# Rows shared by neighbouring groups of edges: merged once at the end instead of carried from group to group

## What was changed

A group's window now has 121 nodes: its first node and the 120 after it. The sums of nodes 1 to 120 are stored to `agg` as before; the sum of node 0, the first row, goes by a transfer of its own into row `g` of a tile `shared` in SBUF. No group waits for the sums of another, and the carry matmuls are gone. After the last store the shared rows are merged: a matmul with the matrix `same_base` (groups by groups, 1 where two groups begin with the same node) adds the rows of one node, an indirect gather reads what `agg` holds for these nodes, VectorE adds the two, and an indirect scatter writes the result back. The tests that choose between this stage and the general one use 120 in place of 127 and 128.

```diff
+REACH = 120
+COLS = REACH + 1
...
+                sp.dma_start(t["agg"][0:1, :], zeros[0:1, :]).then_inc(s_ztab, 16)
...
-                            sp.dma_start(keep["node_col"][:, :], t["node_no"][0:1, :].rearrange("o p -> p o")
+                        with nc.allow_non_contiguous_dma(reason="one column of first nodes"):
+                            sp.dma_start(keep["base_col"][:, :], t["dst"][0:1, :, 0:1].rearrange("o g j -> g (o j)")
                                          ).then_inc(s_nodes, 16)
...
-                        chain(nc.vector.tensor_scalar(spread[:, at:at + 1], spread[:, at:at + 1], -float(P - 1), None,
+                        chain(nc.vector.tensor_scalar(spread[:, at:at + 1], spread[:, at:at + 1], -float(REACH), None,
...
-        member = sb("member", [P, M, GROUP, P])
-        memberT = sb("memberT", [P, T, GROUP, P], BF16)
+        member = sb("member", [P, M, GROUP, COLS])
+        memberT = sb("memberT", [COLS, T, GROUP, P], BF16)
...
-        summed = sb("summed", [P, Q, ROW])
-        carried = sb("carried", [P, GROUPS - 1])
+        summed = sb("summed", [COLS, Q, ROW])
+        shared = sb("shared", [GROUPS, ROW])
+        shared_before = sb("shared_before", [GROUPS, ROW])
+        base_col = sb("base_col_f", [GROUPS, 1])
+        same_base = sb("same_base", [GROUPS, GROUPS])
...
                 def store(g):
                     base = base_of(g)
                     if g >= 1:
-                        sp.wait_ge(s_put[(g - 1) % Q], 16 * ((g - 1) // Q + 1))
+                        sp.wait_ge(s_put[(g - 1) % Q], 32 * ((g - 1) // Q + 1))
                     sp.wait_ge(d["evac"], g + 1)
-                    sp.dma_start(t["agg"][bass.ds(base, P), :], summed[:, g % Q, :]).then_inc(s_put[g % Q], 16)
+                    sp.dma_start(t["agg"][1:, :][bass.ds(base, REACH), :], summed[1:COLS, g % Q, :]
+                                 ).then_inc(s_put[g % Q], 16)
+                    sp.dma_start(shared[g:g + 1, :], summed[0:1, g % Q, :]).then_inc(s_put[g % Q], 16)
...
                     gather_group(pool, t, keep, g, None if g < S else (
                         lambda j: wait_alone(pool, d["sums"], (g - S) * GROUP + j + 1, s_pool_on)))
+                at_bases = bass.IndirectOffsetOnAxis(ap=keep["base_col"][:, :], axis=0)
+                pool.wait_ge(s_put[(GROUPS - 1) % Q], 32 * ((GROUPS - 1) // Q + 1))
+                pool.indirect_dma_start(out=shared_before[:, :], out_offset=None, in_=t["agg"][0:NODES, :],
+                                        in_offset=at_bases).then_inc(s_before, 16)
+                pool.wait_ge(s_whole, 1)
+                pool.indirect_dma_start(out=t["agg"][:, :], out_offset=at_bases, in_=shared[:, :], in_offset=None,
+                                        bounds_check=ROWS - 1, oob_is_err=False).then_inc(s_back, 16)
+                pool.wait_ge(s_back, 16)
...
-                        member[:, g % M, :, :], node_no.unsqueeze(1).to_broadcast([P, GROUP, P]),
-                        keep["rel"][:, g * GROUP:(g + 1) * GROUP].unsqueeze(2).to_broadcast([P, GROUP, P]),
+                        member[:, g % M, :, :], node_no.unsqueeze(1).to_broadcast([P, GROUP, COLS]),
+                        keep["rel"][:, g * GROUP:(g + 1) * GROUP].unsqueeze(2).to_broadcast([P, GROUP, COLS]),
...
+                    if u == 0:
+                        dve.wait_ge(s_same, 1)
+                        nc.vector.tensor_scalar(same_base[:, :], keep["bases"][0:GROUPS, :], base_col[:, 0:1], None,
+                                                ALU.is_equal).then_inc(s_same, 1)
+                dve.wait_ge(s_merged, 1)
+                dve.wait_ge(s_before, 16)
+                nc.vector.tensor_tensor(shared[:, :].rearrange("p (a w) -> p a w", a=2), merged,
+                                        shared_before[:, :].rearrange("p (a w) -> p a w", a=2), ALU.add
+                                        ).then_inc(s_whole, 1)
...
-                        last = nc.tensor.transpose(member_t[:, j * P:(j + 1) * P], member16(g, j), ident16[:, :])
+                        last = nc.tensor.transpose(member_t[0:COLS, j * P:(j + 1) * P], member16(g, j), ident16[:, :])
...
-                    for j in range(GROUP - 1):
+                    for j in range(GROUP):
                         pe.wait_ge(d["msg"], g * GROUP + j + 1)
-                        add_tile(g, j, j == 0, False).then_inc(d["sums"], 1)
-
-                def add_carried(g):
-                    if g >= 1:
-                        pe.wait_ge(d["evac"], g)
-                        for a in range(2):
-                            nc.tensor.matmul(sums_of(g)[0:1, a, :], carried[:, g - 1:g],
-                                             summed[:, (g - 1) % Q, a * HALF:(a + 1) * HALF], start=False, stop=False)
-                    pe.wait_ge(d["msg"], (g + 1) * GROUP)
-                    add_tile(g, GROUP - 1, False, True).then_inc(d["sums"], 1)
+                        add_tile(g, j, j == 0, j == GROUP - 1).then_inc(d["sums"], 1)
+
+                def merge():
+                    pe.wait_ge(s_same, 2)
+                    pe.wait_ge(s_put[(GROUPS - 1) % Q], 32 * ((GROUPS - 1) // Q + 1))
+                    pe.wait_ge(d["evac"], GROUPS)
+                    for a in range(2):
+                        last = nc.tensor.matmul(merged[:, a, :], same_base[:, :], shared[:, a * HALF:(a + 1) * HALF],
+                                                start=True, stop=True)
+                    last.then_inc(s_merged, 1)
...
-                pe.wait_ge(s_carried, 1)
-                for u in rounds(5, 1):
+                for u in rounds(5, 0):
                     stage(u + 3, at_edges)
                     stage(u + 5, transpose)
-                    stage(u - 1, add_carried)
                     stage(u, add_up)
+                merge()
```

More of the change, by code:

```diff
@@ L275, in _ @@
                         sp.dma_start(keep["node_no"][:, :], t["node_no"]).then_inc(s_nodes, 16)
-                        with nc.allow_non_contiguous_dma(reason="one column of node numbers"):
-                            sp.dma_start(keep["node_col"][:, :], t["node_no"][0:1, :].rearrange("o p -> p o")
+                        with nc.allow_non_contiguous_dma(reason="one column of first nodes"):
+                            sp.dma_start(keep["base_col"][:, :], t["dst"][0:1, :, 0:1].rearrange("o g j -> g (o j)")
                                          ).then_inc(s_nodes, 16)
@@ L284, in _ @@
                 sp.wait_ge(s_nodes, 32)
-                sp.wait_ge(s_ztab, 32)
+                sp.wait_ge(s_ztab, 48)
                 for b in range(NODE_TILES // BATCH - 2, NODE_TILES // BATCH):
@@ L303, in _ @@
                 pool.wait_ge(s_edges, 48)
-                pool.wait_ge(s_ztab, 32)
+                pool.wait_ge(s_ztab, 48)
                 for n in range(NODE_TILES - R, NODE_TILES):
@@ L405, in edges @@
                                                       ALU.mult))
-                        chain(nc.vector.tensor_scalar(spread[:, at + 2:at + 3], spread[:, at + 2:at + 3], -float(P),
+                        chain(nc.vector.tensor_scalar(spread[:, at + 2:at + 3], spread[:, at + 2:at + 3], -float(REACH),
                                                       None, ALU.add))
@@ L755, in attend_windows @@
         coef = psum[:, 6, 0:GROUP * HEADS]
-        node_no = psum[:, 6, GROUP * HEADS:GROUP * HEADS + P]
+        node_no = psum[:, 6, GROUP * HEADS:GROUP * HEADS + COLS]
+        merged = psum[0:GROUPS, 0:2, 0:HALF]
         s_no_kept = sem("node_no_kept")
-        s_carried, s_i16 = sem("carried_set"), sem("w_ident16_set")
+        s_same, s_i16 = sem("same_base_set"), sem("w_ident16_set")
+        s_merged, s_whole = sem("shared_merged"), sem("shared_whole")
+        s_before, s_back = sem("shared_before_read"), sem("shared_put_back")
         s_pool_on = sem("w_pool_went_on")
@@ L766, in sums_of @@
         def sums_of(g):
-            return psum[:, 2 * (g % 2):2 * (g % 2) + 2, 0:HALF]
+            return psum[0:COLS, 2 * (g % 2):2 * (g % 2) + 2, 0:HALF]
         def edge_dst(g):
@@ L811, in _ @@
                 for g in range(GROUPS - Q, GROUPS):
-                    sp.wait_ge(s_put[g % Q], 16 * (g // Q + 1))
+                    sp.wait_ge(s_put[g % Q], 32 * (g // Q + 1))
             @block.gpsimd
@@ L871, in messages @@
                             .to_broadcast([P, 2, HEADS // 2, HD]), ALU.mult).then_inc(d["msg"], 1)
-                nc.vector.tensor_copy(node_no, keep["node_no"][:, :]).then_inc(s_no_kept, 1)
-                nc.vector.scalar_tensor_tensor(carried[:, :], keep["bases"][:, 0:GROUPS - 1], keep["node_col"][:, 0:1],
-                                               keep["bases"][:, 1:], ALU.add, ALU.is_equal).then_inc(s_carried, 1)
+                nc.vector.tensor_copy(node_no, keep["node_no"][:, 0:COLS]).then_inc(s_no_kept, 1)
+                nc.vector.tensor_copy(base_col[:, :], keep["base_col"][:, :]).then_inc(s_same, 1)
```

(8 more changed lines are left out.)

## What the kernel has to compute

```python
def _L0_gnn_ref(feat, dist, src, dst, W, b, w_att_src, w_att_dst):
    h = jax.nn.leaky_relu(feat @ W.T + b, negative_slope=NEG_SLOPE)
    h = h.reshape(N, NUM_HEADS, OUT_DIM)
    e_src = jnp.sum(h * w_att_src, axis=-1)
    e_dst = jnp.sum(h * w_att_dst, axis=-1)
    e = jax.nn.leaky_relu(e_src[src] + e_dst[dst], negative_slope=NEG_SLOPE)
    m = jax.ops.segment_max(e, dst, num_segments=N)
    ex = jnp.exp(e - m[dst])
    s = jax.ops.segment_sum(ex, dst, num_segments=N)
    a = ex / s[dst] * dist
    msg = h[src] * a[:, :, None]
    out = jax.ops.segment_sum(msg, dst, num_segments=N)
    return out.reshape(N, NUM_HEADS * OUT_DIM)
...
x = x + _L0_gnn_ref(_layernorm(x, axis=-1), edge_attr_8, src, dst, L0_gnn_W, L0_gnn_b, L0_gnn_w_att_src, L0_gnn_w_att_dst)
x = x + _L0_ffn_ref(_layernorm(x, axis=-1)[None], L0_ffn_Wa, L0_ffn_ba, L0_ffn_Ws, L0_ffn_bs)[0]
```

## Baseline

| | |
|---|---|
| time, median of 3 (lowest to highest) | 1726.34 us (1721.52 to 1731.31) |
| profiled execution: its own time, its span | 1725.77 us, 1724.0 us |
| PE busy, instructions | 1433.2 us (83%), 6496 |
| PE weight loads busy | 955.9 us (55%) |
| DVE busy | 1145.7 us (66%) |
| ACT busy | 389.0 us (23%) |
| POOL busy | 951.2 us (55%) |
| gathers (software DMA queue) | 208.78 MB, 43.4% of 16 engines' span |
| other transfers (hardware DMA queue) | 115.59 MB, 19.9% |
| matmuls that add the rows up (L906) | 810.5 us busy, 3136 records |
| matmuls of the carried row (L922) | 127.5 us busy, 444 records |

### One profiled run, no edit

How to read it: one execution, slowest core, us unless ns; L and a number is a source line. 1 busy time by engine, 2 the same in 40 slices (tenths; PEclk the granted TensorE clock), 3 DMA queues, 4 the chain that set the end, 5 groups by cost and what they waited for, 6 DMA issues and landing times. The chain is left out here.

```text
span 1724.0 us, 21643 instructions
## 1 busy us (share of the span) xinstructions
PE 1433.2 (83%) x6496; PEld 955.9 (55%) x6496; DVE 1145.7 (66%) x2698; ACT 389.0 (23%) x890; POOL 951.2 (55%) x980
## 2 busy tenths in 40 slices
PE   8999308988878888888888888888888892899997
PEld 3434106666656665665665666666666660455555
DVE  4888528666665665666665665756666647788874
ACT  6676202111111111111111111111111111223322
POOL 3676765666666666666666666666666601233322
PEclk9999758999999998999899998889889995788988
DMA  7877565776777776777676766777776615244431
GB/s 242 267 235 217 171 185 158 204 211 199 207 200 204 210 208 197 207 200 214 198 206 200 209 197 201 207 203 202 213 203 201 201 56 171 74 159 174 172 109 64
DMA packets 146145, 325.66 MB, mean 189 GB/s; under 512 B 41321, under 2 KB 41577, under 8 KB 146037
## 3 DMA queue, kind: packets, MB, share of 16 engines
q0 software_dynamic: 62720, 208.78, 43.4%
q1 hardware_dynamic: 83316, 115.59, 19.9%
HBM read 268.05 MB, written 56.24 MB: 188 GB/s over the span
## 5 line engine op out<-in xcount | busy, mean ns | idle before, releaser
L164 POOL DMA_INDIRECT gathered<-table_h,k_src x784 | 743.6, 948 | 441.8 <-issue 201.0
L906 PE MATMUL bank<-gathered,member 128*128 128x260 f32 x3136 | 810.5, 412 | 87.4 <-issue 85.4
L906 PEld LDWEIGHTS bank<-gathered,member 128*128 128x128 f32 x3136 | 626.4, 204 | 278.6 <-issue 161.5
L869 DVE TENSOR_TENSOR gathered<-gathered,bank 128x512 f32<-128x512 f32 x784 | 478.7, 681 | 3.8
L938 ACT ACTIVATE summed<-bank 128x520 f32<-128x520 f32 x112 | 67.7, 604 | 957.1 <-PE bank L906 849.0
L832 DVE TENSOR_REDUCE at_dst<-bank 128x56 f32<-128x168 f32 x112 | 36.8, 329 | 254.1 <-remote 229.8
L825 DVE TENSOR_TENSOR member<-bank,k_rel 128x896 f32<-128x896 f32 x112 | 121.6, 1088 | 103.4 <-PE bank L906 94.1
L1121 POOL TENSOR_TENSOR res<-x_in,y 128x2048 f32<-128x2048 f32 (+1 forms) x13 | 61.6, 4740 | 232.5 <-DMA out<-res 155.4
L1204 PE MATMUL bank<-h,w 128*128 128x512 f32 (+1 forms) x338 | 176.3, 669 | 0.0
L469 PE MATMUL bank<-wc,xT 128*128 128x512 f32 x392 | 169.7, 594 | 6.6 <-DMA xT<-in_xT 5.7
L890 PE MATMUL bank<-w_ident,member 128*128 128x128 bf16 x784 | 74.6, 229 | 109.1 <-issue 46.9
(11 more groups left out here) (125 smaller groups left out, 891.5 us busy)
## 6 DMA issues: line engine op xcount, KB each, us to landing
table_agg<-summed SPq DMA_DIRECT2D x112, 260.0 KB
table_h<-hrow SPq DMA_DIRECT2D x49, 260.0 KB, 2.2
xt<-in_x SPq DMA_DIRECT2D x49, 256.0 KB, 4.1
xT<-in_xT SPq DMA_DIRECT2D x49, 256.0 KB, 3.9
gathered<-table_h,k_src POOLq DMA_INDIRECT x784
agg_in<-table_agg SPq DMA_DIRECT2D x12, 1040.0 KB, 7.7
x_in<-in_x SPq DMA_DIRECT2D x12, 1024.0 KB, 5.4
out<-res SPq DMA_DIRECT2D x12, 1024.0 KB, 4.3
```

Of the source, the lines that this page charges most:

```text
L164: pool.indirect_dma_start(out=keep["gathered"][:, g % SLOTS, j, :], out_offset=None, in_=t["h"][:, :], in_offset=bass.IndirectOffsetOnAxis ...
L869: nc.vector.tensor_tensor(values, values, by_half(coef[:, j * HEADS:(j + 1) * HEADS]).unsqueeze(3) .to_broadcast([P, 2, HEADS // 2, HD]), ...
L906: last = nc.tensor.matmul(sums_of(g)[:, a, :], member[:, g % M, j, :], gathered[:, g % S, j, a * HALF:(a + 1) * HALF], start=start, stop=stop)
```

## Measured

The edit cost 1.0% of the run time.

The changed kernel takes 1739.54 us (median of 15 runs, 1726.22 to 1750.61), the kernel before 1721.01 us in as many runs beside it: a ratio of 1.010, 95% interval 1.007 to 1.013. It is slower by 1%, where 1605 us were forecast. The profiled execution took 1738.69 us, its span is 1736.8 us.

The account below looks back on a forecast made before the run. The prediction took PE's work to bound the summing stage, with POOL's 8.8 us to a group as the next floor. 1726 - 131 (carry matmuls) + 10 (the end) = 1605 us, range 1565 to 1655.

Parts of the forecast that it names:

- the carry matmuls: Summing stage, every round: taking them out saves 1.25 us a group over 105 groups, 131 us.
- PE paces it: Summing stage: PE sets the 10.5 us to a group; POOL alone would need 8.8 us, the next floor.
- The end: After the last store: two more transfers of some 3 us each and two short operations, about 10 us once.
- The second transfer of each group: Each group's store loses rows but gains a second small transfer, off the path.
- The narrower tiles: Adding matmuls: they save nothing, since a matmul's time goes with the 260 columns it streams.
- The strongest rival: Summing stage: gathers' traffic paces, freed PE time becomes waiting, end costs 12 us: about 1738 us; slower given 0.08.

## Afterwards

### Why the prediction was wrong

**The main cause.** The prediction took PE's work for what sets the pace of the stage that sums the rows, so that matmuls taken out of a round (PE's work for one group of edges) would come out of the time: 131 us were forecast for the carry matmuls, and with these alone left out 16 came (1708.3 us against 1724.7). The stage keeps about 10.5 us to a group nearly whatever PE has to do: with the carry matmuls 10.5, in the changed kernel 10.7, with 12 of the 28 adding records of a group left out 10.5. POOL sets it: its seven gathers take 8.75 us, and it stands still for 1.8 to 2.0 us more. With one gather of seven issued, and all of PE's work kept, a group takes 6.8 us and the kernel 1342.9 us; where POOL issued one gather of seven but still waited for each of the seven tiles, it took 1329.7 us. With all gathers and an eighth of their bytes it took 1742.7 us, as the changed kernel (1739.5), so the cause isn't the traffic. Whether it is POOL's issuing as such or the number of descriptors that it makes, these runs don't separate: each kept or cut both.

**How the two are coupled.** Counted in the records of the changed kernel's trace, over the 60 stretches in which POOL issued for more than 9 us without a stop: matmuls that start on PE per microsecond. The first row counts a stretch as long as POOL is still issuing in it (all 60 up to 9 us, 26 of them in the last column).

```
us since POOL went on:       0    1    2    3    4    5    6    7    8    9   10   11   12   13
matmul starts:             5.6  4.4  4.5  4.3  5.8  5.3  6.7  6.5  6.3  5.8  3.0  1.5  1.3  0.5

us from POOL's stop:        -4   -3   -2   -1    0    1    2    3
matmul starts:             4.2  3.0  2.5  1.3  1.1  2.1  2.8  4.2
```

After some 10 us of unbroken issuing PE all but stops, though the products that it is to add have been ready for 9 to 20 us; 2 to 3 us after POOL stops it is back.

The traces show what comes between: PE's signals are recorded late. The signal that ends a group's seven transposes came over 1 us after them in 66 of the 102 groups for which the changed kernel's trace has it (270 to 1400 us), 13.9 us late at most; before, in 65 of 103. Raised 4 to 8 us after POOL went on, it was late in 32 cases of 33. With one gather of seven it was late in none of 106, with a stop of POOL after every group in one of 90. The signals of VectorE and ScalarE that the changed kernel's trace holds came within 0.02 us. The ends of matmuls are modelled, but it isn't they that are late: with 12 of 28 adding records left out, the signals of seven tiles that PE summed one after the other in 3.7 us came within 0.26 us of each other.

So POOL stops for slots that are free: at each of its 82 stops in the changed kernel, and at each of 81 before, PE's matmuls on the tile whose slot POOL wanted had ended before POOL stopped, half of them 6.5 us before it and more (5.1 in the kernel before). The two take turns, and the time that POOL stands still is nearly the same whatever PE's work is: its stops of over 1 us between 270 and 1370 us make up 193 us before, 207 us after, 195 us with the carry alone left out, 197 us with 12 of 28 adding records left out and 219 us with a filler of the carry's size put back. With a stop put in after every seven gathers (8.5 us of issuing) PE's idle time without a named cause fell from 32.6 us in 200 to almost nothing; the stops then cost more than they gave, 1879.7 us. What in the chip holds PE and its signals while POOL issues, no run here shows; that stays open, as does whether it happens in an execution of which no trace is taken.

**The step that failed.** "PE paces it" rested on two rows: PE busy for 8.6 of 10.5 us with its two kinds of matmul, and POOL waiting for PE. Both rows are as read, but the second isn't what it seems: at all 81 stops PE was done with the tile that POOL waited for, and only the signal was missing. The same trace held a hint that PE's work wasn't the limit: a round of PE took 7.31 us as soon as the gathers were over, and 10.5 us while they ran. The rounds at the end lack 14 small matmuls (12.3 and 6.6 us busy over 19 groups, 1.0 us to a group), so that some 2 us of a round had no reason in PE's work. The prediction used that row to size the carry (0.97 us) and not to ask where these 2 us went. PE's idle time ahead of the adding matmuls had "issue" as its releaser, which means that the profile shows no wait that explains it.

**A better gauge of PE's load.** The Trainium skill, page "Perfetto Trace Analysis", section "Identifying the Most-Contended Engine", says that matmul busy time is a poor measure of how near TensorE is to its limit, and names the busy share of the weight loads, beside the share of peak arithmetic, as a better one. The trace agrees: weight loads were busy for 124.6 of 200 us before, and for 168.5 of 200 us in the run with one gather of seven, where PE ran without a gap.

**The clock** followed PE's stops. The granted clock from 700 to 900 us fell from 0.91 to 0.85 with the change, and to 0.73 where PE had the least to do; it was 1.00 where PE never stopped. Dense matmuls alone didn't bring it down to half (1.2 GHz): in the run with one gather PE was busy for 200 of 200 us at full clock.

**The end was sized too low.** The forecast gave it about 10 us: two transfers and two short operations. The two transfers took what was said, 3.3 and 3.0 us for the gather and the scatter. It left out POOL's drain at the end of its block, 8.2 us, which ran beside the sums before and is on the path now. The end cost 17.2 us, 9.0 without the drain.

**The second transfer of each group** was called off the path. With it and the merge left out, the narrower window kept, the kernel took 0.990 of the time of before, against 1.010 for the whole change: 28 us by the medians, 35 by the ratios, and the end explains 17 of them. The rest wasn't taken apart; in the two profiled executions the stage is 7.9 us longer with the transfer.

**What was right.** The narrower tiles save nothing and cost nothing that these runs show: with them but without transfer and merge the ratio is 0.990, as with the carry alone left out. A round without the carry is shorter where PE does set the pace: 6.2 us after 7.31, in the last four rounds, behind the last gather. The strongest rival, pacing by the gathers' traffic, was given 1738 us; 1739.5 were measured. That it came so near is luck in part: its mechanism was off, since the traffic doesn't count, and its 12 us for the end were 17.2, while the carry's 16 us and the second transfer's cost, neither of which it had, went against each other.

**The balance.** The carry taken out alone gives 1% (1708.3 us against 1724.7). The transfer and the merge take 2%. So the change ends 1% slower.

### What to carry to other kernels

When an engine looks like the bottleneck, compare one round of its work in the busy stretch with a like round where the neighbours are quiet; if it takes 10.5 us there and 7.3 us here, and the work left out of the second is 1 us, ask what stretches it before you take work off it. Where engines wait for one another, set the end of the instruction beside the time of its signal: a wait can be for a signal that is late, and not for work that is late. Idle time without a releaser in the midst of a piece of program is a sign, and the cheapest experiment is to take the suspected neighbour's work away, then the suspected engine's. Work that is moved to the end of a block puts on the path whatever that engine does last, its drain included.

### What the runs showed of the hardware

- Matmuls whose data has been ready for 9 us and more thin out to one or two per microsecond, and fewer, after GpSimd has issued indirect gathers for some 10 us without a stop (one each 1.25 us), and come back 2 to 3 us after it stops. Rows of 260 bytes do it as rows of 2080.
- In the same stretches TensorE's completion signals are recorded up to 13.9 us after the matmul that raises them (15.2 us with 12 of 28 adding records left out), several together once GpSimd has stopped; those of VectorE and ScalarE in the same trace come within 0.02 us. With one gather of seven none of TensorE's is late.
- GpSimd's drain at the end of a block lasted 8.2 us in the changed kernel, though the last of its 784 gathers was 46 us past, and 2.35 us where a seventh of the gathers was issued.
